# Attention of a two-layer decoder: heads paired on the two 64-row halves, all stacks resident, maxima split on GpSimd

## The diff under test

Heads are kept in pairs: heads 2j and 2j+1 lie in rows 0 to 63 and 64 to 127 of one stack, with the 8 features of a head spread at a stride of 8 rows, so that each slot is one DMA to 16 rows for all 8 pairs. A score matmul uses 64 rows, and two that follow each other use different halves. A stack takes half the space; all four batches' stacks fit and are built at the start, ahead of most of the loads. "b" covers one pair and one key chunk. The score banks are 4, 5 and 6; VectorE reduces banks 4 and 5 in one instruction and bank 6 in another. Maxima are handled in units of 16 columns (four heads) instead of 32 (eight heads): GpSimd splits them into the three parts, four transposes turn all parts together, ScalarE copies them out once, and two DMAs store them. In the cross attention the scores of head pairs use the two halves, in two groups of four pairs instead of three groups of up to six heads, with the mask stored four times. The rotated attention gets the same treatment, with its stacks all resident. The EARLY projections of the cross attention come at later steps.

```diff
-EARLY = (100, 104, 108, 116)
+EARLY = (113, 117, 121, 125)
 ROUND = (4, 5, 7)
-HALF = NH // 2
+AHEAD = 34
+UNIT = 2 * 2 * TB
+N_A = NB * NH * TB
 
...
+        q_st = sb("q_st", [P, NB, NJ, SEQ], BF16)
+        max_t = sb("max_t", [P, 3 * UNIT])
+        max_b = sb("max_b", [P, 2, TB, 6 * NJ], BF16)
+        max_p = sb("max_p", [6 * NJ, 2, SEQ], BF16)
+
...
+        def half(u):
+
+            return slice(ROWS_2 * u, ROWS_2 * u + ROWS_2)
+
+        def every(s):
+
+            return slice(s, P, 8)
+
+        def max_rows(u):
+
+            at = ROWS_2 * u + MAX_AT
+            return slice(at, at + 17, 8)
...
+        k_st = arena[:, 8192:].bitcast(BF16).rearrange("p (b j q) -> p b j q", b=NB, j=NJ)
...
+            for b in range(NB):
+                yield ("qk", b, (2 * b, 2 * b + 1))
+                yield ("stack", b, ())
+            for b in range(NB):
+                yield ("v", b, (b,))
...
+                if k < NB * NH * 2:
+                    if k == 0:
+                        for i in range(UNIT + 4):
+                            yield ("a", i, ())
+                        yield ("max", 0, (6,))
+                        made = UNIT + 4
+                    yield ("b", k, ())
+                while made < min(N_A, 2 * k + AHEAD):
+                    yield ("a", made, ())
                     made += 1
+                    if made % UNIT == 0:
+                        ready[k + 2] = made // UNIT - 1
+                if k in ready:
+                    yield ("max", ready[k], (6,))
+                g, hh = divmod(k, 4)
                 if hh == 1 and g > 0:
...
+            def stacks(t, b, src, part_of, made):
+
+                for j in range(3):
+                    sp.wait_ge(S[made[j]], b + 1)
+                    for s in range(SLOTS):
+                        if part_of[s] == j:
+                            sp.dma_start(t[every(s), b, :, :], src[:, j, :]).then_inc(S[f"stack_dma{b}"], 16)
+
...
+            def max_stack(u, b, j0, nj):
+
+                for i in range(2):
+                    sp.dma_start(q_st[max_rows(i), b, j0:j0 + nj, :], max_p[3 * nj * i:3 * nj * (i + 1), u % 2, :])\
+                      .then_inc(S[f"m_dma{u % 4}"], 16)
+
...
+            def turn_max(u, src, n, bank):
+
+                out = take(bank, ("m_cp", u + 1)).bitcast(BF16)
+                for t in range(TB):
+                    last = nc.tensor.transpose(out[0:n, t * P:(t + 1) * P], src[:, t, 0:n], ident_b[:, :])
+                last.then_inc(S["m_t"], 1)
...
+                    u, r = divmod(i, UNIT)
+                    b, j, t, h = u // 4, 2 * (u % 4) + r // 8, r // 2 % TB, half(r % 2)
+                    if i % (4 * UNIT) == 0:
                         pe.wait_ge(S[f"stack_dma{b}"], 16 * 2 * SLOTS)
-                    out = take(banks[0], ("a_max", i + 1))
-                    mm(out, tall(q_st, b, MAX_ROW, h, t * P, t * P + P), tall(k_st, b, MAX_ROW, h, 0, SEQ))\
-                        .then_inc(S["a_s"], 1)
+                    out = take(score_bank(i), ("a_max", reduced(i)))
+                    mm(out, q_st[h, b, j, t * P:t * P + P], k_st[h, b, j, :]).then_inc(S["a_s"], 1)
...
+                elif kind == "b":
+                    q, r = divmod(i, 8)
+                    b, j, c = q // 4, 2 * (q % 4) + r // 2 % 2, 2 * (r // 4) + r % 2
+                    if r == 0:
+                        pe.wait_ge(S[f"m_dma{q % 4}"], 32 * (q // 4 + 1))
+                    for u in range(2):
+                        out = take(2 * (i % 2) + u, ("exp", i + 1))
+                        last = mm(out, k_st[half(u), b, j, c * P:c * P + P], q_st[half(u), b, j, :])
+                    last.then_inc(S["st"], 1)
...
+                        for i in range(2):
+                            out = [take(2 * i + u, ("x_z", 2 * n + i + 1)) for u in range(2)]
+                            for jj in range(4):
+                                for u in range(2):
+                                    last = mm(out[u][:, jj * CTX:(jj + 1) * CTX],
+                                              q_st[half(u), b, 4 * i + jj, t * P:t * P + P],
+                                              kc_st[half(u), 4 * i + jj, b, :])
...
+            def copy_max(u, n, bank):
+
+                act.wait_ge(S["m_t"], u + 1)
+                if u >= 2:
+                    act.wait_ge(S[f"m_dma{(u - 2) % 4}"], 32 * ((u - 2) // 4 + 1))
+                nc.scalar.copy(max_p[0:n, u % 2, :], ps[0:n, bank, :].bitcast(BF16)[:, 0:SEQ]).then_inc(S["m_cp"], 1)
...
+                    if i % 3 == 0 and i < N_A - 1:
+                        continue
+                    if u >= 3:
+                        dve.wait_ge(S["m_lo"], u - 2)
                     dve.wait_ge(S["a_s"], i + 1)
-                    nc.vector.tensor_reduce(max_t[:, u % 2, r % TB, r // TB:r // TB + 1], ps[:, banks[0], :], AX_X,
-                                            ALU.max, negate=True).then_inc(S["a_max"], 1)
+                    at = i % (3 * UNIT)
+                    if i % 3 == 1:
+                        out, src = max_t[:, at - 1:at + 1], ps[:, 4:6, :]
+                    else:
...
+            def split_max(u, src, out, work):
+
+                if u >= 2:
+                    pool.wait_ge(S["m_t"], u - 1)
+                hi, mid, lo = out
+                after(nc.gpsimd.tensor_copy(hi, src))
+                after(nc.gpsimd.tensor_tensor(work, src, hi, ALU.subtract))
+                after(nc.gpsimd.tensor_copy(mid, work))
+                nc.gpsimd.tensor_tensor(lo, work, mid, ALU.subtract).then_inc(S["m_lo"], 1)
...
+                elif kind == "max":
+                    pool.wait_ge(S["a_max"], reduced(UNIT * i + UNIT - 1))
+                    at = UNIT * (i % 3)
+                    by_tile = max_b[:, i % 2, :, 0:12].rearrange("p t (i x j) -> p x j t i", i=2, x=3)
+                    split_max(i, max_t[:, at:at + UNIT].rearrange("p (j t i) -> p j t i", j=2, t=TB),
+                              [by_tile[:, x] for x in range(3)],
...
-    return w.reshape(*w.shape[:-1], NH, HD).swapaxes(-1, -2).reshape(w.shape)
+    heads = w.reshape(*w.shape[:-1], NJ, 2, HD)
+    return np.moveaxis(heads, (-3, -2, -1), (-1, -3, -2)).reshape(w.shape)
```

More of the change, by code:

```diff
@@ L115, in transformer @@
             g_hf g_raw g_d g_exp g_oh g_oht g_ohf e_h e_g e_o out dve pool""".split()
-        names += [f"stack_dma{b}" for b in range(NB)] + [f"m_dma{u}" for u in range(2 * NB)]
+        names += [f"stack_dma{b}" for b in range(NB)] + [f"m_dma{u}" for u in range(4)]
         names += [f"x_dma{n}" for n in range(2 * (NB + 1))]
@@ L213, in transformer, with fill_q, fill_k, z_at @@
         block = ctx.enter_context(nc.Block())
+        ones_2 = float(np.array([0x3F803F80], np.uint32).view(np.float32)[0])
+        def fill_q(engine, b):
+            return engine.memset(r0[:, 2048 * b:2048 * (b + 1)], 0.0)
+        def fill_k(engine, b):
+            return engine.memset(arena[:, 8192 + 2048 * b:8192 + 2048 * (b + 1)], ones_2)
+        def z_at(h):
+            return 8 * (h // 8) + 4 * (h % 2) + h // 2 % 4
         def with_banks(steps, uses):
@@ L224, in self_attention @@
         def self_attention():
-            for kind, i, banks in with_banks(self_steps(), {"a": 1, "max": 1, "norm": 1, "ln_b": 1, "proj": 3,
-                                                                  "cross": 2}):
-                yield kind, i, ([0, 1, 2], [3, 6, 7])[i] if kind == "proj" and i < 2 else banks
+            yield from self_steps()
         def rotated_attention():
-            yield from with_banks(rotated_steps(), {"q": 2, "a": 3, "max": 1, "norm": 1, "at": 1, "wo": 1,
-                                                    "ln_b": 1, "qkv": 4})
+            n = 0
@@ new lines, in rotated_attention @@
+            for kind, i in rotated_steps():
+                if kind == "q":
+                    yield kind, i, (4, 5)
+                elif kind == "a" and i < TB:
+                    yield kind, i, ((4, 0), (2, 4), (0, 2), (4, 0))[i]
+                elif kind == "a":
+                    yield kind, i, (4, 4)
+                elif kind in ("max", "norm", "at", "wo", "ln_b", "qkv"):
+                    free = ROUND if i == NB - 1 and kind != "max" else (7,)
+                    banks = [free[(n + j) % len(free)] for j in range(TB if kind == "qkv" else 1)]
+                    n += len(banks)
+                    yield kind, i, banks
+                else:
+                    yield kind, i, ()
@@ L233, in self_steps, with reduced, score_bank @@
+        def reduced(i):
+            return 2 * (i // 3) + 1 + (i % 3 == 2)
+        def score_bank(i):
+            return 4 + i % 3
         def self_steps():
             made = 0
[L237 to L246, removed]
-                if k in EARLY:
[L248 to L254, removed]
-                    made += 1
[L256 to L264, removed]
-                if hh == 1 and g > 0:
[L266 to L282, removed]
+            for b in range(NB):
```

(110 more changed lines are left out.)

356 lines of the change are left out of this document (142 added, 214 removed).

## What the kernel has to compute

```python
# layer 0
x = layernorm(x + self_attention(x))               # 16 heads, scores 512 x 512, softmax(q k^T / sqrt(8)) v
x = layernorm(x + cross_attention(x, ctx, mask))   # 16 heads, scores 512 x 77
x = layernorm(x + ffn(x))
# layer 1
x = layernorm(x + rwkv(x))
x = layernorm(x + rotated_cross_attention(x, ctx)) # rotary q and k, scores 512 x 77
x = layernorm(x + attention_and_experts(x))
```

## Where the time went without the edit

| | |
|---|---|
| time before, median of 3 | 1022.79 us (1021.25 to 1027.68) |
| span of the profiled execution | 1023.7 us |
| TensorE busy, matmuls / weight loads | 633.1 us (62%) / 329.2 us (32%) |
| VectorE busy | 620.5 us (61%) |
| ScalarE busy | 449.2 us (44%) |
| GpSimd busy | 190.6 us (19%) |
| mean granted TensorE clock | 0.768 |
| first exponential of self-attention starts at | 73.8 us |
| last one starts at | 340.7 us |

### Its profile

The page is one execution under the profiler, slowest core; times in us unless marked ns, Lnnn a source line. Parts: engine busy times, 40 slices in busy tenths (PEclk is TensorE's granted clock), DMA queues, the critical chain, the costliest instruction groups (busy, mean ns, idle before and its releaser), DMA issues.

```text
span 1023.7 us, 10437 instructions
## 1 busy us (share of the span) xinstructions
PE 633.1 (62%) x3583; PEld 329.2 (32%) x3604; DVE 620.5 (61%) x1267; ACT 449.2 (44%) x810; POOL 190.6 (19%) x255
## 2 busy tenths in 40 slices
PE   2488886858875668786552332331565585439993
PEld 1012222212221256553441221220333342337652
DVE  4387774766750477622877889877544343973543
ACT  2016564646664546554231644552243353024553
POOL 3000000000000244403432324312100001450121
PEclk8559997989997769887775555555677798668997
DMA  8500041050023220000000300020211200000000
GB/s 294 92 15 1 2 51 13 2 63 0 2 36 46 31 31 1 2 1 1 0 1 8 11 0 0 1 31 1 32 18 20 32 3 0 1 1 1 1 21 21
DMA packets 24900, 22.73 MB, mean 22 GB/s; under 512 B 8704, under 2 KB 24072, under 8 KB 24592
## 3 DMA queue, kind: packets, MB, share of 16 engines
q1 hardware_dynamic: 24848, 22.06, 13.2%
HBM read 7.08 MB, written 1.05 MB: 8 GB/s over the span
## 4 chain that ended last, share of the span: by engine, by line
PE 37%; DVE 28%; ACT 11%; issue 8%; DMA 7%; SPq 5%; POOL 3%; ACTq 0%; DVEq 0%; POOLq 0%
PE ps L517 29%; DMA arena<-parts 5%; PE ps L524 5%; DVE max_t L1156 3%; SPq L427 3%; ACT x_t L852 3%; PE ps L637 2%; SPq L434 2%; DVE ln_st L1113 1%; DVE arena L1425 1%; DVE arena L1211 1%; DMA q_st<-max_p 1%; DVE arena L1271 1%; DVE arena L1442 1%; DVE arena L1204 1%
## 5 line engine op out<-in xcount | busy, mean ns | idle before, releaser
L1156 DVE TENSOR_REDUCE max_t<-ps 128x1 f32<-128x512 f32 x256 | 159.1, 681 | 66.4 <-PE ps L517 66.3
L517 PE MATMUL ps<-arena,q_st 125*128 125x512 bf16 (+2 forms) x768 | 143.1, 297 | 85.0 <-DMA arena<-parts 42.6
L909 ACT ACTIVATE arena<-ps 128x1024 f32<-128x1024 f32 x128 | 128.8, 1024 | 95.8 <-PE ps L517 92.8
L1537 POOL TENSOR_TENSOR ln_rs<-ln_mv,consts 128x4 f32<-128x4 f32 x32 | 7.6, 239 | 628.6 <-DVE ln_mv L1116 628.5
L517 PE MATMUL ps<-arena,v_aug 128*32 128x512 f32 (+1 forms) x768 | 107.7, 634 | 26.7 <-ACT o_f L915 16.5
L517 PE MATMUL ps<-q_st,arena 128*128 128x512 bf16 (+1 forms) x299 | 109.6, 404 | 8.1 <-DMA q_st<-max_p 6.0
L517 PEld LDWEIGHTS ps<-arena,q_st 125*128 125x128 bf16 (+1 forms) x768 | 53.0, 110 | 188.7 <-DVE max_t L1156 72.5
L517 PE MATMUL ps<-mats,arena 128*128 128x128 f32 x544 | 77.3, 296 | 14.2 <-POOL arena L1605 12.5
L517 PEld LDWEIGHTS ps<-mats,arena 128*128 128x128 f32 x544 | 69.9, 205 | 24.6 <-DVE arena L1230 12.6
L524 PE MATMUL ps<-mats,x_t 128*128 128x128 f32 x80 | 20.0, 397 | 82.3 <-ACT x_t L852 82.3
L852 ACT ACTIVATE x_t<-ln_in,ln_rs 128x128 f32<-128x128 f32 x96 | 39.5, 485 | 35.9 <-POOL ln_rs L1540 35.9
(11 more groups left out here) (210 smaller groups left out, 1141.3 us busy)
## 6 DMA issues: line engine op xcount, KB each, us to landing
q_st<-parts SPq DMA_DIRECT2D x72, 128.0 KB
arena<-parts SPq DMA_DIRECT2D x24, 128.0 KB
mats<-in_mats SPq DMA_DIRECT2D x1, 2688.0 KB, 14.4
x_t<-in_x_t SPq DMA_DIRECT2D x1, 1024.0 KB
out_x<-x_t SPq DMA_DIRECT2D x16, 64.0 KB, 1.6
rows<-in_rows SPq DMA_DIRECT2D x1, 960.0 KB
arena<-parts SPq DMA_DIRECT2D x48, 19.2 KB
x_f<-in_x_f SPq DMA_DIRECT2D x1, 768.0 KB, 5.3
```

The costliest lines, as they stand in the source:

```text
L517: return nc.tensor.matmul(out, lhs, rhs, start=start, stop=stop, **k)
L909: nc.scalar.activation(e_buf[:, g % 2, hh, :, :], ps[:, 2 * (i % 2):2 * (i % 2) + 2, :], ACT.Exp, scale=SCALE).then_inc(S["exp"], 1)
L1156: nc.vector.tensor_reduce(max_t[:, u % 2, r % TB, r // TB:r // TB + 1], ps[:, banks[0], :], AX_X, ALU.max, negate=True).then_inc(S["a_max" ...
```

## Forecast, written ahead of the run

The prediction took self-attention to be bound by the in-order TensorE stream, broken by stack-copy waits, and VectorE afterwards. 1022.8 - 81 - 24 - 16 - 4 = 898 us, plus some for new waits: 905, range 865 to 950.

## Measured

The edit cost 4.1% of the run time.

The kernel took 1066.43 us, median of four runs (1060.51 to 1074.35), against 1025.24 before: a ratio of 1.041, 95% interval 1.036 to 1.047. The forecast was 905 us.

A forecast was written before the change was run, and what follows sets the result against it.

The forecast's parts named there:

- Self-attention, which was to give 105 us with its head: First layer's self-attention: its steps from 267 to 186 us, -81, and an earlier first exponential, -24.
- VectorE becomes the limit, 128 steps at 1.45 us: Self-attention steps: with paired halves side by side, VectorE's work sets the pace; 128 steps take 186 us instead of 267.
- TensorE falls to about 1.0 to 1.1 us a step: Self-attention: the two halves of a pair run side by side, cutting TensorE's time from about 1.60 us a step.
- The stack waits go, about 45 us: Self-attention: resident stacks remove waits of 20.2, 18.5 and mostly 10.6 us, leaving 218 us, 1.70 a step.
- The head, -24 us: Start of self-attention: first maximum at 28 us instead of 41.5, first exponential near 49 instead of 73.
- The rotated attention, -16 us: Later attention, 130 us with all engines under 65% busy: resident stacks and fewer copies save 16 us.
- a way to slower by a falling clock: Self-attention: halves do not overlap, clock falls from 0.93 to 0.5, kernel about 1093 us; chance of slower 0.03.
- Cross attention, -4 us: Cross attention: paired scores save 4 us, while its transposes and softmax stay.

## Looking back

### Why the prediction was wrong

**The measured outcome: slower by 4.1%, for two causes.** Self-attention, which was to give 105 us with its head, gave 6: a new order of work made its 128 steps (each ends in one exponential of two banks) 2.18 us long instead of 1.87 before, outside the waits for copies, and 1.45 in the forecast. Undoing the two changes of order there (two score banks reduced and given back at once, eight value matmuls in one block) brought the kernel from 1066.4 to 1020.9 us. From the first exponential of the rotated attention to the last layer, 32 us were lost. TensorE ran there at a granted clock of 0.53 instead of 0.81, and was busy 89.4 us instead of 66.1 with the same 470 matmul records in the rotated attention; and the projections of the last layer were put on a single bank.

**"VectorE becomes the limit, 128 steps at 1.45 us" is the step that failed.** The sizes of VectorE's work were about right: a double reduction took 1.22 us (forecast 1.13), the whole stage 161.6 us of VectorE (forecast 173). So was the reading that paired halves run side by side: two 64-row matmuls took 0.39 us together. The Trainium skill, TensorE: Matmul & The Clock Gate, Part 3, says that matmuls in distinct row groups run concurrently; the trace agrees by that number. But a sum of busy times sets a step only where the engine always has work waiting. Three score banks hold at most 1.7 us of VectorE's work. The change gave them back two at a time, so that TensorE waited about 0.9 us for them again and again, and it put eight value matmuls in one block of 1.9 us (up to 3.6 us at half clock), behind which VectorE idled 2.3 us. In the kernel before, the same matmuls went in two blocks and every bank was free by itself. With single reductions alone the kernel took 1045.1 us and the stage 262.8 instead of 279.3; with the value matmuls split alone 1045.0 and 261.4; with both 1020.9 and 237.3. VectorE's idle time ahead of its maxima, the wait for the first store left out, fell with both from 90 to 49 us. The Trainium skill, TensorEngine Tiling (Array Packing), Performance Considerations, warns that tiling speeds up TensorE but not the emptying of PSUM. The trace agrees: the 256 maxima kept VectorE busy 155.2 us in the whole kernel against 159.1 before.

**"TensorE falls to about 1.0 to 1.1 us a step" failed too.** It was busy 193.3 / 128 = 1.51 us a step, and 1.41 with both orders undone, against 1.60 before. The score matmuls for the maxima get one or two banks at a time and often stand alone: they kept TensorE busy 0.30 us each instead of 0.39. Those for the exponentials, issued in pairs, fell from 0.38 to 0.23. And even with both orders undone a step took 1.85 us, as good as the 1.87 before. So no run shows a shorter step from pairing; what self-attention won in that run, 267.9 to 237.3 us, is about what the stack waits were worth. What holds the remaining 0.4 us a step above the forecast stays open.

**How much of this the clock did is not separated.** The stage ran at 0.85 with the new order, 0.86 with single reductions, 0.88 with the value matmuls split, 0.94 with both, and 0.94 before. The 16.5 us of the single reductions came at almost the same clock. For the rest: the same self-attention code took 279 us at 0.85 and 301 at 0.77 in two kernels, which would make 0.09 of clock worth some 25 us, an estimate that stretches two points beyond themselves. Letting every score matmul read all 128 rows raised the clock to 0.95 and left the stage at 280.9 us, but gave up the overlap at the same time.

**"The stack waits go, about 45 us" was oversized.** No wait for a stack is left inside the stage. But the sum took off 49 us, the length of three pieces of the chain, as if nothing ran in them, and then divided what was left by all 128 steps. Eleven steps ran in them; at 1.87 us each, the waits were worth about 49.3 - 20.6 = 29 us. The longer steps, 0.31 us x 128 = 40, used these up, and 11 more.

**"The head, -24 us" was mis-sized: -17.5.** The first maximum started at 19.6 us, earlier than the 28 forecast, but the first exponential at 56.3, later than 49. The first unit's maxima were ready to be stored at 33.0 us and left at 49.8, because the one in-order DMA queue had the stacks of batches three and four ahead of them, themselves behind the loads; and with the DMA engines full, the matmul that needed them started at 55.7. The forecast left the queue's order out. GpSimd's split itself took 1.2 us and was no matter. No run put the store first.

**"The rotated attention, -16 us" had the wrong sign: +32.** It counted the waits that resident stacks remove and held the clock fixed. These waits did go: before, TensorE stood idle 9.8 and 8.8 us while the next stacks were copied. But its idle time in the stage fell only from 35.1 to 32.5 us, since others came, and its busy time rose by 23.3. The forecast named a way to slower by a falling clock, but in self-attention, down to 0.5, and with halves that do not overlap; there the clock fell to 0.85, and the halves did overlap. What fell to half was the clock of the rotated attention.

With all 128 rows in each score matmul it stayed at 0.50 for most of the stage, and with the second group of score matmuls moved behind the step's own it was at 0.54; with both it was 0.86, and the stage took 96.8 us instead of 121.9. So paired halves and this order of work hold the clock down together. Whether it is the waits in that order is not shown: the move cut TensorE's idle time for the two score banks only from 11.8 to 7.2 us. These are single profiled executions; that the kernel with both took 1049.3 us in the median, and with the move alone 1066.8, goes the same way. A burst of filler matmuls brought the clock to 1.00 for some 40 us, and two exponential steps then took 4.8 us instead of 5.6. The Trainium skill, TensorE: Matmul & The Clock Gate, Part 1, knows two levels that follow TensorE's recent activity. The slices agree on the levels: long stretches at 0.50 (1.2 GHz) and at 1.00 (2.4 GHz). What the chip counts as activity no run here shows.

**The single bank for the projections of the last layer is a part of its own.** Except for the last batch they were given one bank, where they had three before. Those of the third batch, in the changed kernel, after the last exponential:

```profile
879.69 1.62 PE L537 MATMUL ps<-mats,x_f 128*128 128x384 f32 x2 [0.77 <-ACT x_f L879]
881.96 1.65 PE L537 MATMUL ps<-mats,x_f 128*128 128x384 f32 x2 [0.65 <-DVE arena L1246]
884.26 1.65 PE L537 MATMUL ps<-mats,x_f 128*128 128x384 f32 x2 [0.65 <-DVE arena L1246]
886.56 1.65 PE L537 MATMUL ps<-mats,x_f 128*128 128x384 f32 x2 [0.65 <-DVE arena L1246]
```

and before, over three banks at the full clock:

```profile
852.99 2.85 PE L517 MATMUL ps<-mats,x_f 128*128 128x384 f32 x8 [0.68 <-ACT x_f L860]
```

8.5 us against 2.9. In the kernel with the moved group and all rows, those of an earlier batch met the full clock with the same single bank:

```profile
850.64 0.88 PE L541 MATMUL ps<-mats,x_f 128*128 128x384 f32 x2 [0.34 <-ACT x_f L883]
852.17 0.91 PE L541 MATMUL ps<-mats,x_f 128*128 128x384 f32 x2 [0.65 <-DVE arena L1250]
853.74 0.91 PE L541 MATMUL ps<-mats,x_f 128*128 128x384 f32 x2 [0.65 <-DVE arena L1250]
855.30 0.91 PE L541 MATMUL ps<-mats,x_f 128*128 128x384 f32 x2 [0.65 <-DVE arena L1250]
```

That makes 5.6 us from first start to last end: 2.7 us of the loss are the bank and 2.9 the clock. The first two batches' projections lie inside the rotated attention and take 8.5 us each as well (2.7 and 3.4 before). So of the 32 us some 16 can lie in the three sets of projections, about 8 of them through the bank, an estimate that takes them to lie on TensorE's path; no run gave them their banks back.

**"Cross attention, -4 us" had the wrong sign too.** From the last self-attention exponential to the first rotated one the changed kernel takes 417.0 us against 407.7. About 6 of these 9 us have come by the start of the feed-forward (481.8 and 482.2 us in the two kernels). No run was spent on them, and their cause stays open.

### What to carry to other kernels

A step's length under a shared, in-order TensorE stream is the busy time of the limiting engine only if that engine's queue (its banks) covers the longest block ahead of it: lay the block's length beside the work that the banks hold, here 1.9 to 3.6 us against 1.7, before calling an engine the limit. A piece of the chain that waits for a copy is not a standstill: count what the other steps do in it before taking its whole length off. Give banks back one at a time, and keep long blocks split, even where fewer instructions would cost less. Where a change makes TensorE's work shorter or adds waits to its stream, reckon the stage at the clock levels that the trace shows, and look at the granted clock of each stage, also of stages that are not the aim.

### What the runs showed of the hardware

- Less work for TensorE can go with more time: with twice the rows in each score matmul and one group of them moved, the rotated attention was 25 us shorter, at a granted clock of 0.86 instead of 0.53.
- The same self-attention code took 278.8 to 301.2 us in kernels that differ only behind it, with the clock going from 0.85 to 0.77. Whether that goes with the kernel or with the single execution is open: four executions of the changed kernel took 1060.5 to 1074.4 us, at mean clocks of 0.715 to 0.696. Such a stage is a poor yardstick unless the medians of whole runs go the same way.
- A maximum over two banks took 1.22 us and over one 0.68, back to back about 1.14 and 0.60: joining two saves about 0.06 us, far less than the wait that it brings.
- With one bank, four projections of 384 columns took 5.6 us at the full clock and 8.5 at half of it; over three banks at the full clock they took 2.9.
- A stack copy to 16 rows at a stride of 8 kept the queue 0.60 us in the median, as a copy to 8 adjoining rows did (0.64). At the start, with the DMA engines full, it landed 4.6 us after its issue in the median.
